# GpSimd's scan products in one instruction per state, a softplus that runs tile by tile, and a front loaded and projected in two k halves

## The chip, the cores and the metric

The kernel runs on all 8 cores of one Trainium2 chip. Each core does one batch entry's half: 4 batch entries, 2 halves of 256 tokens. Nothing is exchanged between the cores. The time is the device time of the slowest core in microseconds, as a median of several executions.

## The reference

The input `x` is 4 x 512 x 512, the context 4 x 512 x 256. Two layers, each a cross part and a feed-forward part, are added to `x` through gates:

```
x = x + tanh(g) * mamba(ctx, z = layernorm(x))           # 1
x = x + tanh(g) * bitnet_ffn(layernorm(x))               # 2
x = x + tanh(g) * rope_cross_attention(layernorm(x), ctx)# 3
x = x + tanh(g) * quantised_linear(layernorm(x))         # 4
```

The change touches part 1 and some loads beside it:

```
x  = in_proj_w @ ctx                      # 512 channels, 512 steps
u  = silu(causal_conv4(x) + conv_b)
dt_lo, B, C = x_proj_w @ u                # 16, 16, 16 rows
delta = softplus(dt_proj_w @ dt_lo + dt_proj_b)
for each of 16 states n, along the steps t:
    state[n] = state[n] * exp(delta * A[n]) + delta * u * B[n]
    y       += C[n] * state[n]
y = (y + D * u) * silu(z)
```

## The kernel before

A core keeps channels on the 128 partitions, in `ET` = 4 tiles of 128 channels (512 in all), and the steps along the row. It computes the 512 steps of the first stages for both halves of the sequence, but runs the recurrence itself only over its own 256 steps. What the earlier 256 steps leave in each state is got without a scan: `to_end` holds the sum of `delta` from each earlier step to the end, `reach` = exp(A * `to_end`), and a small product with the rows of B gives the state at the start (`weigh_rows`, `dot_rows`, `copy_dots`, `move_dots`, `copy_starts`).

The order of the work is written out by hand, engine by engine; semaphores tie the engines. In order of time:

- **Loads.** SP's queue issues every load in program order (L306 to L315 and on): the small constants `packed`, the context and `w_in`, `w_xdt`, the context and `w_k` for the keys, the identity, then half of the gate weight, `x_all`, the rest of the gate weight and half of the up weight. The B and C rows go to HBM after `dtlo` is there (L324) and come back broadcast over the partitions (`load_rows`, L321).
- **In-projection and convolution.** TensorE multiplies each of the four channel tiles over two k halves (L418; fp32 products appear as two instructions in the trace). ScalarE does the last tap (L784), VectorE the other three (L1051), ScalarE the SiLU (L788). TensorE then does two key projections (L401), the x-projection over four tiles (L426), a third key projection, the four step projections (L431), and the fourth.
- **Softplus.** ScalarE does |v| for four tiles (L813), exp for four (L816), ln for four (L819). VectorE takes max(v, 0) (L1063) and adds (L1073); after each it sums backwards into `to_end` (L1078). The driving term `du` = `delta` * `u` is made for the core's own steps by VectorE (L1079) and for the earlier steps by GpSimd (L1421), from a `u` that GpSimd masked (L1412).
- **Scans.** For each state n: ScalarE makes exp(A delta) into PSUM (`decay_step`, L840) and `reach` of state n + 3 (`decay_to_end`, L828). GpSimd makes `dbu` = `du` * B (`drive`, L1431) and `prod` = state * C (`weigh_states`, L1439), each in two instructions of two channel tiles. VectorE runs four scans (L1139). TensorE adds `prod` up (`sum_states`, L476). Two buffers of `dbu`, `hs` and `prod` alternate by n.
- **Weights on the side.** While the scans run, the ternary weights are made in chunks of 2048 columns: a sum of magnitudes and a rounding on ScalarE (L766, L771), a cut and a floor on VectorE (L1116, L1122). `act_work` and `dve_work` give each piece a place by k = 4n + e.
- After the scans come gating, the feed-forward part, attention and the last linear layer, with code that the change leaves alone.

## Time and profile before

| | us |
|---|---|
| median of 3 runs (322.49 to 323.56) | 322.88 |
| the profiled execution's own time | 322.46 |
| its span, slowest core (core 5) | 320.4 |
| TensorE busy | 259.2 |
| VectorE busy | 247.5 |
| ScalarE busy | 197.2 |
| GpSimd busy | 143.4 |
| span of the 8 cores | 315.2 to 320.4 |

The profile comes from one execution and shows the slowest core. Its times start at the core's first instruction; the execution's own time has some 2 us around the span. Busy shares are averages over stages with different limits, so a stage is read from its own stretch and from which wait ends last there. PE is TensorE, DVE VectorE, ACT ScalarE, POOL GpSimd, SPq the DMA queue of SP. [...]

### The profile page before, as it was taken

Reading aid. Unit: us, or ns where it says so; the run is one execution under the profiler, and the core shown is the slowest. Engines: PE = TensorE matmul, PEld = TensorE weight load, DVE = VectorE, ACT = ScalarE, POOL = GpSimd, SP = SyncE. Lnnn points to the kernel's source line nnn. Section 1 sums busy time; section 2 is a strip of 40 time slices with the busy share of each in tenths; the row PEclk is TensorE's granted clock in tenths of the full one; section 3 lists DMA queues with packets and bytes.
Section 4 is the critical chain, followed back from the end, with each engine's and each line's share of the span. In section 5 each row is a group of like instructions: output and inputs, shape, how many; then the busy total and the mean of one; then the engine's idle time right before and its main releaser. Section 6 shows DMA issues by size and latency. Waiting matters only on the chain.

```text
span 320.4 us, 4629 instructions; the slowest of 8 cores (315.2 to 320.4 us)
## 1 busy us (share of the span) xinstructions
PE 259.2 (81%) x1630; PEld 141.7 (44%) x1630; DVE 247.5 (77%) x425; ACT 197.2 (62%) x304; POOL 143.4 (45%) x142
## 2 busy tenths in 40 slices
PE   4899536596548867979869969898878999999995
PEld 1344224354225444534359748544422444445441
DVE  3295797788998999889898899624768888866574
ACT  4163969999869999999723110545413666685321
POOL 0009376789978999993204971000121111110010
PEclk9698975677995997899979979999995999999999
DMA  6999588000799933000425510294421210000001
GB/s 144 335 319 316 178 190 214 8 0 2 258 170 266 265 93 134 0 1 0 86 104 92 97 20 1 47 208 75 142 60 47 54 30 1 4 1 20 0 2 65
DMA packets 14075, 32.45 MB, mean 101 GB/s; under 512 B 2946, under 2 KB 3938, under 8 KB 13026
## 3 DMA queue, kind: packets, MB, share of 16 engines
q1 hardware_dynamic: 13476, 32.05, 37.4%
q8 instruction: 13, 0.21, 0.3%
q0 software_dynamic: 576, 0.10, 0.2%
q14 instruction: 10, 0.08, 0.1%
HBM read 26.70 MB, written 0.56 MB: 85 GB/s over the span
## 4 chain that ended last, share of the span: by engine, by line
PE 48%; DVE 26%; ACT 16%; issue 6%; DMA 2%; POOL 1%; DVEq 0%; SPq 0%; POOLq 0%
PE ps L672 6%; PE ps L706 6%; ACT work L828 5%; PE ps L652 4%; PE ps L558 4%; ACT ps L840 4%; PE ps L401 4%; ACT work L771 3%; PE ps L418 3%; DVE work L1312 2%; PE ps L476 2%; DMA shared<-in_w_in 2%; PE ps L579 2%; DVE work L1089 2%; PE ps L598 2%
## 5 line engine op out<-in xcount | busy, mean ns | idle before, releaser
L1312 DVE TENSOR_REDUCE work<-ps 128x1 f32<-128x512 f32 x64 | 41.6, 685 | 10.2 <-PE ps L652 10.0
L1139 DVE TENSOR_TENSOR_SCAN shared<-ps,rows_values,work 128x256 f32<-128x256 f32 x64 | 45.9, 737 | 1.7 <-ACT ps L840 1.7
L1439 POOL TENSOR_TENSOR rows_values<-shared,down 128x512 f32<-128x512 f32 x30 | 43.7, 1468 | 4.0 <-DVE shared L1139 3.8
L958 ACT ACTIVATE work<-ps 128x1024 f32<-128x1024 f32 x32 | 32.7, 1023 | 19.3 <-PE ps L706 18.9
L1431 POOL TENSOR_TENSOR work<-work,down 128x512 f32<-128x512 f32 x32 | 42.0, 1334 | 1.2 <-DVE work L1079 1.2
L476 PE MATMUL ps<-rows_values,ident_ones 128*128 128x512 f32 x64 | 34.2, 658 | 0.0
L456 PE MATMUL ps<-work,rows_t 128*32 128x128 f32 x256 | 12.1, 314 | 25.8 <-DVE work L1089 25.8
L828 ACT ACTIVATE work<-work,packed 128x256 f32<-128x256 f32 x64 | 31.4, 496 | 2.4 <-DVE work L1078 2.4
L840 ACT ACTIVATE ps<-work,packed 128x256 f32<-128x256 f32 x64 | 29.0, 460 | 5.2 <-DVE shared L1139 4.7
L652 PE MATMUL ps<-work 96*128 96x512 bf16 x64 | 26.9, 427 | 3.0 <-DVE work L1312 3.0
L1496 POOL DMA_DIRECT2D work<-work x16 | 8.1, 508 | 46.1 <-ACT work L943 40.7
L448 PE MATMUL ps<-ident_ones,work 128*128 128x128 f32 x128 | 23.9, 337 | 5.6 <-ACT work L828 5.6
L771 ACT ACTIVATE work<-work,packed,wrec 128x2048 f32<-128x2048 f32 x13 | 26.9, 2084 | 0.0
L397 PE MATMUL ps<-gate 128*128 128x512 bf16 x104 | 25.0, 394 | 1.2 <-DVE gate L986 1.2
L706 PE MATMUL ps<-work 98*128 98x256 bf16 x128 | 24.5, 284 | 0.0
L456 PEld LDWEIGHTS ps<-work,rows_t 128*32 128x32 f32 x256 | 6.9, 121 | 38.1 <-DVE work L1089 34.1
L1386 POOL TENSOR_SCALAR small<-small 128x1 f32<-128x1 f32 (+1 forms) x7 | 1.7, 236 | 46.4 <-DVE small L1016 46.3
L448 PEld LDWEIGHTS ps<-ident_ones,work 128*128 128x128 f32 x128 | 17.7, 171 | 10.5 <-ACT work L828 5.7
L672 PE MATMUL ps<-work,rows_values 128*32 128x256 f32 x256 | 20.5, 392 | 0.1
L1089 DVE TENSOR_TENSOR work<-ps,work 128x1024 f32<-128x1024 f32 x16 | 19.3, 1206 | 0.1
L579 PE MATMUL ps<-shared,work 128*128 128x256 f32 x64 | 16.0, 414 | 3.0 <-DVE work L1242 2.9
L1396 POOL TENSOR_TENSOR work<-work 128x512 f32<-128x512 f32 x4 | 5.1, 1267 | 28.7 <-DVE work L1038 28.7
(196 smaller groups left out, 519.9 us busy)
## 6 DMA issues: line engine op xcount, KB each, us to landing
work<-in_gate SPq DMA_DIRECT2D x2, 2048.0 KB, 19.8
work<-in_up SPq DMA_DIRECT2D x2, 2048.0 KB, 19.0
down<-rows_hbm SPq DMA_DIRECT2D x8, 512.0 KB, 8.7
work<-in_down SPq DMA_DIRECT2D x2, 2048.0 KB, 18.2
work<-work SPq DMA_DIRECT2D x48, 64.0 KB, 2.4
work<-work SPq DMA_DIRECT2D x46, 32.0 KB, 2.0
work<-in_ctx_kv SPq DMA_DIRECT2D x2, 512.0 KB, 7.1
work<-in_x_all SPq DMA_DIRECT2D x1, 1024.0 KB, 18.4
```

The lines of the kernel that those rows point to most:

```text
L448: last = tr(ps[:, MOVED_BANK + t, e * P:(e + 1) * P], reach[:, n % 2, e, t * P:(t + 1) * P], ident)
L476: mm(ps[:, e // 2, :], ident, pair, start=n == 0, stop=n == DS - 1).then_inc(ysum, 1)
L652: mm(ps[:, n_max % 2, :], qT[0:KROWS, h, t * P:(t + 1) * P], kT[0:KROWS, h, :], start=True, stop=True).then_inc(st_max, 1)
L672: last = mm(ps[row:row + 32, 6, 0:SQ], vx[:, kt, at:at + 32], pt[:, unit % 4, j, :], start=kt == 0, stop=kt == UNITS - 1)
L706: last = mm(ps[:, slot + j // 2, (j % 2) * SQ:(j % 2 + 1) * SQ], kT[0:KROWS + 2, QUAD * q + j, v * P:(v + 1) * P], qT[0:KROWS + 2, QUAD * ...
L771: f(raw_chunk(w, c), raw_chunk(w, c), ACT.Identity, bias=magic, scale=wrec[:, w:w + 1]).then_inc(w_rounded, 1)
L828: f(reach[:, n % 2, e, :], to_end[:, e, :], ACT.Exp, scale=a_neg[:, e, n:n + 1]).then_inc(reached, 1)
L840: f(decay(k), delta[:, 1, e, :], ACT.Exp, scale=a_neg[:, e, n:n + 1]).then_inc(da_ready, 1)
L1139: v.tensor_tensor_scan(hs[:, n % 2, e, :], decay(k), dbu[:, n % 2, e, :], starts[:, n % 2, e:e + 1], ALU.mult, ALU.add).then_inc(scan_done, 1)
L1312: v.tensor_reduce(mx[:, t, h:h + 1], ps[:, n_max % 2, :], AX.X, ALU.max).then_inc(max_done, 1)
L1431: g.tensor_tensor(dbu[:, n % 2, e:e + 2], du[:, 1, e:e + 2], spread(rows_of(n, 0)), ALU.mult).then_inc(dbu_done, 1)
L1439: g.tensor_tensor(prod[:, n % 2, e:e + 2], hs[:, n % 2, e:e + 2], spread(rows_of(n, 1)), ALU.mult).then_inc(prod_done, 1)
```

## The change

1. GpSimd's `drive` and `weigh_states` are one instruction of 128 x 1024 per state instead of two of 128 x 512. The semaphores `dbu_done` and `prod_done` count states.
2. The context and `w_in` are loaded in two k halves with a semaphore each; `packed` goes by ScalarE's queue; SP waits for the lower half before it issues the key loads. The in-projection does all four tiles with k = 0, then all with k = 1.
3. TensorE's key projections are cut up between the x-projection's tiles. `w_x` is laid out so that the `dt_lo` rows stand in all four groups of 32 partitions; each step projection contracts 32 rows, and the bias is a product with a row of ones, done ahead (L446, L451 of the changed kernel).
4. Softplus runs tile by tile on ScalarE and VectorE; max(v, 0) and the sum are one VectorE instruction from PSUM. `du` is made by VectorE for both halves, tile by tile; the mask moves onto the rows of B.
5. ScalarE's tables are loaded by hand: three of the automatic loads of the front go.
6. The sums of the gate weight's chunks 0 and 1 stand behind all four first decays (before: chunk 0 during the first `decay_to_end`, chunks 1 and 2 between the second and third decay); chunks 2 and 3 at k = 1 and 5. The gate's roundings, cuts and floors move 1 to 3 places back.
7. The second half of the gate weight and the first of the up weight are issued after the B and C rows.

```diff
+XDBL_BANK, STEP_BANK, DUT_BANK, BT_BANK = 3, 4, 6, 5
...
-        TOTAL_AT = (1, 8, 14)
+        TOTAL_AT = (2, 8, 14)
...
-        GATE_EARLY = 3
+        GATE_EARLY = 2
...
-        spread_work(act_work, "sum", GATE, (1,), GATE_EARLY)
-        spread_work(act_work, "round", GATE, (9, 12, 14, 17))
+        spread_work(act_work, "sum", GATE, (1, 5), GATE_EARLY)
+        spread_work(act_work, "round", GATE, (12, 14, 16, 18))
...
-        spread_work(dve_work, "cut", GATE, (11, 14, 17, 20))
-        spread_work(dve_work, "floor", GATE, (15, 22))
+        spread_work(dve_work, "cut", GATE, (14, 17, 19, 22))
+        spread_work(dve_work, "floor", GATE, (18, 25))
...
-            return row.unsqueeze(1).broadcast_to([P, 2, SQ])
+            return row.unsqueeze(1).broadcast_to([P, ET, SQ])
...
-            sp.dma_start(packed[:], d["packed"]).then_inc(packed_loaded, 16)
-            load(ctx_scan, "ctx_scan", scan_ctx_loaded)
-            load(w_in, "w_in", scan_ctx_loaded)
-            sp.dma_start(w_xdt, d["w_xdt"]).then_inc(wxdt_loaded, 16)
+            for k, done in enumerate((scan_lower_loaded, scan_upper_loaded)):
+                rows = slice(k * P, (k + 1) * P)
+                sp.dma_start(ctx_scan[:, k, :], d["ctx_scan"][rows]).then_inc(done, 16)
+                sp.dma_start(w_in[:, k, :], d["w_in"][rows]).then_inc(done, 16)
+            sp.wait_ge(scan_lower_loaded, 32)
             load(ctx_kv, "ctx_kv", keys_loaded)
             load(w_k, "w_k", keys_loaded)
+            sp.dma_start(w_xdt, d["w_xdt"]).then_inc(wxdt_loaded, 16)
             sp.dma_start(ident_ones[:], d["ident_ones"]).then_inc(ident_loaded, 16)
+            load(x_all, "x_all", x_all_loaded)
             load_piece(GATE, 0)
-            load(x_all, "x_all", x_all_loaded)
-            load_piece(GATE, 1)
-            load_piece(UP, 0)
...
             load_rows(0)
+            load_piece(GATE, 1)
             load_rows(1)
+            load_piece(UP, 0)
...
-            keep_warm(0, 11)
-            pe.wait_ge(scan_ctx_loaded, 32)
+            keep_warm(0, 14)
+            for k, loaded in enumerate((scan_lower_loaded, scan_upper_loaded)):
+                pe.wait_ge(loaded, 32)
+                for e in range(ET):
+                    last = mm(ps[:, 4 + e, :], w_in[:, k, e * P:(e + 1) * P], ctx_scan[:, k, :], start=k == 0, stop=k == 1)
+                    if k:
+                        last.then_inc(inproj, 1)
...
+            project_step(0)
+            project_half(1, 0)
+            project_step(1)
+            project_half(1, 1).then_inc(kproj, 1)
+            project_step(2)
+            project_half(2, 0)
+            project_step(3).then_inc(xdbl_ready, 1)
             for e in range(ET):
+                rows = slice(32 * e, 32 * (e + 1))
+                mm(ps[:, STEP_BANK + e, :], w_db[rows, :], ones[rows, 0:1].broadcast_to([32, S]), start=True, stop=False)
+            project_half(2, 1).then_inc(kproj, 1)
             pe.wait_ge(dtlo_ready, 1)
             for e in range(ET):
-                mm(ps[:, 4 + (e + 1) % ET, :], w_dt[:, e * P:(e + 1) * P], dtlo, start=True, stop=True).then_inc(dt_ps, 1)
+                rows = slice(32 * e, 32 * (e + 1))
+                mm(ps[:, STEP_BANK + e, :], w_dt[rows, :], dtlo[rows, :], start=False, stop=True).then_inc(dt_ps, 1)
...
-            f(exp_one, one, ACT.Exp)
+            nc.scalar.preload_act_table_set("natural_log_exp_and_others")
+            f(a_neg, a_neg, ACT.Exp).then_inc(set_up, 1)
...
+            step_abs(0)
+            step_exp(0)
+            step_abs(1)
+            step_log(0)
+            step_exp(1)
+            step_abs(2)
+            step_log(1)
+            step_exp(2)
+            decay_to_end(0, 0)
...
             for e in range(ET):
                 decay_step(0, e)
-                if e == 1:
-                    for c in range(1, GATE_EARLY):
-                        sum_chunk(GATE, c)
+            for c in range(GATE_EARLY):
+                sum_chunk(GATE, c)
...
+                stt(delta[:, :, e, :], both(ps[:, STEP_BANK + e, :]), 0.0, both(ab[:, e, :]), ALU.max, ALU.add).then_inc(delta_ready, 1)
...
+            def inputs_of(e):
+                tt(du[:, :, e, :], delta[:, :, e, :], u[:, :, e, :], ALU.mult).then_inc(du_ready, 1)
...
-                for e in range(0, ET, 2):
-                    g.tensor_tensor(dbu[:, n % 2, e:e + 2], du[:, 1, e:e + 2], spread(rows_of(n, 0)), ALU.mult).then_inc(dbu_done, 1)
+                pool.wait_ge(du_ready, ET)
+                g.tensor_tensor(dbu[:, n % 2], du[:, 1], spread(rows_of(n, 0)), ALU.mult).then_inc(dbu_done, 1)
...
-                for e in range(0, ET, 2):
-                    pool.wait_ge(scan_done, ET * n + e + 2)
-                    g.tensor_tensor(prod[:, n % 2, e:e + 2], hs[:, n % 2, e:e + 2], spread(rows_of(n, 1)), ALU.mult).then_inc(prod_done, 1)
+                pool.wait_ge(scan_done, ET * (n + 1))
+                g.tensor_tensor(prod[:, n % 2], hs[:, n % 2], spread(rows_of(n, 1)), ALU.mult).then_inc(prod_done, 1)
```

The order on ScalarE from the copy of the x-projection (`dtlo`) to the first gate sum. Before, |v|, exp and ln go over all four tiles each:

```order
L810 ACTIVATE work<-ps 128x512
L813 ACTIVATE work<-ps,packed 128x512 x4
L816 ACTIVATE work<-work 128x512 x4
L819 ACT_TABLE_LOAD
L819 ACTIVATE work<-work,packed 128x512 x4
L828 ACT_TABLE_LOAD
L828 ACTIVATE work<-work,packed 128x256 x2
L766 ACTIVATE gate,wsum<-work 128x2048
```

In the changed kernel (L848 is |v|, L852 exp, L856 ln, L864 `decay_to_end`):

```order
L844 ACTIVATE work<-ps 128x512 [waits xdbl_ready]
L848 ACTIVATE work<-ps 128x512 [waits dt_ps]
L852 ACTIVATE work<-work 128x512 [waits sp_abs]
L848 ACTIVATE work<-ps 128x512 [waits dt_ps]
L856 ACTIVATE work<-work,packed 128x512 [waits a_step]
L852 ACTIVATE work<-work 128x512 [waits sp_abs]
L848 ACTIVATE work<-ps 128x512 [waits dt_ps]
L856 ACTIVATE work<-work,packed 128x512 [waits a_step]
L852 ACTIVATE work<-work 128x512 [waits sp_abs]
L864 ACTIVATE work<-work,packed 128x256 [waits reach_ready]
```

The three functions of a tile now follow one another, no table load stands between them, and the first `decay_to_end` comes ahead of the fourth tile's |v|.

The order on ScalarE around the first state's four decays (L840 before, L876 now), the gate's sums (L766, now L798) and the third state's `decay_to_end` (L828, now L864). Before:

```order
L840 ACTIVATE ps<-work,packed 128x256 x2
L766 ACTIVATE gate,wsum<-work 128x2048 x2
L840 ACTIVATE ps<-work,packed 128x256 x2
L828 ACTIVATE work<-work,packed 128x256
L780 ACTIVATE work<-work 128x512
```

Now:

```order
L876 ACTIVATE ps<-work,packed 128x256 [waits rowsT_ready] x2
L876 ACTIVATE ps<-work,packed 128x256 [waits k_rest] x2
L798 ACTIVATE gate,wsum<-work 128x2048 [waits raw_loaded_gate0] x2
L864 ACTIVATE work<-work,packed 128x256 [waits moved]
L812 ACTIVATE work<-work 128x512 [waits k_rest]
```

The two sums stood between the second and the third decay; they now stand behind the fourth, ahead of the third state's `decay_to_end` and of the first `split_mid` (L780, now L812).

The order on GpSimd from the driving terms of states 0 and 1 to the first product. Before:

```order
L1421 TENSOR_TENSOR work<-work 128x256 x4
L1431 TENSOR_TENSOR work<-work,down 128x512 x4
L1400 TENSOR_TENSOR work<-work 128x512
L1439 TENSOR_TENSOR rows_values<-shared,down 128x512 x2
L1431 TENSOR_TENSOR work<-work,down 128x512 x2
```

Now:

```order
L1486 TENSOR_TENSOR work<-work,down 128x1024 x2
L1463 TENSOR_TENSOR work<-work 128x512
L1493 TENSOR_TENSOR rows_values<-shared,down 128x1024
L1486 TENSOR_TENSOR work<-work,down 128x1024
```

Every product is one instruction of 1024 columns, and the four of L1421 are gone from this engine.

## Rows read from the trace of the kernel before

**Rows 1.** Stages of core 5: us, busy of PE, PEld, DVE, ACT, POOL; clock; DMA.
```profile
0.00:51.00 51.00, 35.94 (x93) 16.58 (x93) 32.66 (x63) 29.55 (x49) 20.12 (x25) 0.82 0.85 241
51.00:100.30 49.30, 30.60 (x223) 19.62 (x224) 43.53 (x64) 44.77 (x80) 41.40 (x31) 0.78 0.46 128
100.30:151.00 50.70, 42.45 (x261) 23.60 (x259) 46.31 (x80) 50.22 (x83) 45.20 (x35) 0.91 0.32 90
```
**Rows 2.** Timeline of PE, front: start, us, engine, line, out<-in, count, idle before.
```profile
9.04 9.61 PE L418 MATMUL ps<-work,shared 128*128 128x512 f32 x16 [4.03 <-DMA shared<-in_w_in]
22.27 4.38 PE L426 MATMUL ps<-work,shared 128*128 128x512 f32 x8
28.57 4.38 PE L431 MATMUL ps<-work,shared 128*128 128x512 f32 x8
...
69.30 0.64 PE L456 MATMUL ps<-work,rows_t 128*32 128x128 f32 x16
```
**Rows 3.** Timeline of DVE: convolution, softplus, driving term, transposed copy.
```profile
13.77 9.07 DVE L1051 SCALAR_TENSOR_TENSOR work<-ps,packed,work 128x511 f32<-128x511 f32 x12 [7.80 <-ACT work L784]
37.37 0.69 DVE L1035 TENSOR_TENSOR work<-ps,cos 128x512 f32<-128x512 f32 x1 [2.10 <-PE ps L401]
41.27 0.67 DVE L1073 TENSOR_TENSOR work<-work 128x512 f32<-128x512 f32 x1
41.97 0.69 DVE L1078 TENSOR_TENSOR_SCAN work<-work 128x255 f32<-128x255 f32 x1
46.56 1.68 DVE L1079 TENSOR_TENSOR work<-work 128x1024 f32<-128x1024 f32 x1
49.67 1.22 DVE L1081 COPY work<-ps 128x1024 f32<-128x1024 f32 x1 [1.43 <-PE ps L492]
```
**Rows 4.** Timeline of ACT: x-projection's copy, softplus.
```profile
26.68 0.60 ACT L810 ACTIVATE work<-ps 128x512 f32<-128x512 f32 x1 [1.67 <-PE ps L426]
29.83 0.69 ACT L813 ACTIVATE work<-ps,packed 128x512 f32<-128x512 f32 x1 [2.55 <-PE ps L431]
...
33.57 2.18 ACT L816 ACTIVATE work<-work 128x512 f32<-128x512 f32 x4
35.77 1.28 ACT L819 ACT_TABLE_LOAD   x1
37.06 2.56 ACT L819 ACTIVATE work<-work,packed 128x512 f32<-128x512 f32 x4
```
**Rows 5.** DMA issues, from issue to landing.
```profile
rows_hbm<-work SPq DMA_DIRECT2D x1, 32.0 KB, 9.9
```
**Rows 6.** Timeline of ACT: a gate sum beside the first decays.
```profile
51.80 1.89 ACT L766 ACTIVATE gate<-work 128x2048 bf16<-128x2048 f32 x1
...
55.98 0.88 ACT L840 ACTIVATE ps<-work,packed 128x256 f32<-128x256 f32 x2 [0.29 <-DVE work L1043]
```
**Rows 7.** Timeline of POOL: the first products, and two beside a cut.
```profile
57.88 1.16 POOL L1400 TENSOR_TENSOR work<-work 128x512 bf16<-128x512 f32 x1 [4.61 <-ACT work L780]
59.00 1.28 POOL L1439 TENSOR_TENSOR rows_values<-shared,down 128x512 f32<-128x512 f32 x1
60.54 1.27 POOL L1439 TENSOR_TENSOR rows_values<-shared,down 128x512 f32<-128x512 f32 x1 [0.27 <-DVE shared L1139]
...
72.31 3.49 POOL L1439 TENSOR_TENSOR rows_values<-shared,down 128x512 f32<-128x512 f32 x2
...
143.47 2.49 POOL L1439 TENSOR_TENSOR rows_values<-shared,down 128x512 f32<-128x512 f32 x2
```
**Rows 8.** VectorE's cuts: durations of L1116, min/median/max, by weight.
```profile
L1116 DVE TENSOR_SCALAR gate<-work x4: 1302/1750/2210, 72.5 to 90.8; 128x2048 bf16<-128x2048 f32 x4
L1116 DVE TENSOR_SCALAR down<-work x4: 1219/1220/1227, 158.8 to 166.7; 128x2048 bf16<-128x2048 f32 x4
```
**Rows 9.** Groups of the page: POOL's products and ACT's decays, with idle before.
```profile
L1439 POOL TENSOR_TENSOR rows_values<-shared,down 128x512 f32<-128x512 f32 x30 | 43.7, 1468 | 4.0 <-DVE shared L1139 3.8
L840 ACT ACTIVATE ps<-work,packed 128x256 f32<-128x256 f32 x64 | 29.0, 460 | 5.2 <-DVE shared L1139 4.7
```

190 lines of the change are left out of this document (103 added, 87 removed).

## The prediction

> **What bounds the kernel now.** I read the stages first, then the engines' timelines in the front, then GpSimd, VectorE and ScalarE in the scans. The profiled execution took 322.46 us, its span is 320.4 us, and the median shown is 322.88 us, 0.42 us above it. The sum is made on the execution and then moved to the median. The change touches the first 151 us.
>
> In the front, to 51 us, no engine is full: TensorE has 35.9 of 51 us, VectorE 32.7, ScalarE 29.6 [rows 1]. It is a chain. TensorE waits 4.03 us for `w_in` and starts at 9.04; its 16 instructions take 9.61 us [rows 2]. The convolution fills VectorE from 13.77 to 22.84 [rows 3]. The x-projection starts at 22.27, behind two key projections, and ends at 26.65 [rows 2]. Then comes softplus, in three sweeps over four tiles, to `du` at 48.24 and the transposed copy of the driving term (L1081), which ends at 50.89 [rows 3, 4]. I call this end T0, since all of the scans hang on it.
>
> In the scans three engines are near their limit at once. From 51 to 100.3 us VectorE is busy 43.5 of 49.3 us, ScalarE 44.8, GpSimd 41.4; from 100.3 to 151 ScalarE has 50.2 of 50.7 [rows 1]. GpSimd waits only 4.0 us in all for scans before its 30 products (L1439), ScalarE 4.7 us before its decays [rows 9]. Whoever is late here is not forgiven.
>
> **The front, step by step.**
> - Loads: 512 KB instead of 1024 KB must be there for the first product. Between no gain (9.04) and the end of half the wait for `w_in` at about 6, I take 6. The first finished tile now needs ten instructions instead of four, since all four tiles' k = 0 come first: 6.0 us at the mean pitch of 9.61 / 16 = 0.60 [rows 2]; I take 5.0, since the wait of 4 us ahead of them, after which the clock was low, is halved. With 0.9 us for ScalarE's tap the convolution starts at 11.9 (bounds 11 and 13.8) instead of 13.77 and ends at 21.0, 9.07 us long as before: 1.8 us gained.
> - x-projection: three of its four tiles are done while the convolution runs. Behind the last SiLU one product of two instructions is left, at the 4.38 / 8 = 0.55 us pitch of [rows 2] 1.1 us. `xdbl` is there at 22.9 instead of 26.65. ScalarE has by then a table load of 1.28 us [rows 4] behind the last SiLU, so `dtlo` ends near 23.8 instead of 27.28: 3.5 us gained so far.
> - Step projections: before, 4.38 us for eight instructions [rows 2], behind a key projection. Now four products contract 32 rows each, in different row groups. The trace has no such form; the nearest is L456, with 32 columns in each group, 16 instructions in 0.64 us [rows 2]: these overlap. The bounds are 1.1 us (all at once) and 4.4 us (one after another), for the bias and again for the steps. I take the first, by the nearest row. All four step banks are then ready at about 26.4.
> - Softplus: the first tile takes 0.69 + 2.18 / 4 + 2.56 / 4 = 1.9 us on ScalarE [rows 4], to 28.6. Two table loads of 1.28 us (L819 and L828) are gone. From there VectorE sets the pace: per tile a sum from PSUM at 9.07 / 12 = 0.76, a backward sum of 0.69 and a driving term of 0.67 us [rows 3], 8.5 us for four; one key rotation stands between, 1.4 us (twice its first instruction of 0.69 [rows 3], since the two that follow have half the columns), and the B rows 0.2. That is 10.1 us and 38.7; with some 0.6 us of handovers 39.3.
> - Then two transposes and the copy of 1.22 us [rows 3]: T0 = 41.3 to 41.5 instead of 50.89, **9.5 us earlier**. From both sides: 7 (row groups one after another, clock low) to 11.
> - The B and C rows took 9.9 us to HBM [rows 5] behind 5 MB of weights. With those moved behind them they are no longer near the path. GpSimd's masks and its four driving terms go with them; they were hidden.
>
> **The scans, counted from T0.**
> - ScalarE's order. Before, two gate sums ran from 51.80 until 0.29 us ahead of 55.98, 3.9 us [rows 6], exactly in the time in which decays 3 and 4 waited for bank 2, which VectorE frees only after its first scan. Now ScalarE idles there and does the two sums behind. The third state's `decay_to_end`, the first `split_mid` and the decays of state 1 all come 3.9 us later. GpSimd already waited 4.61 us for that `split_mid` before its first product [rows 7], and the scans of state 1 need the decays. **3.9 us lost.** The fourth gate sum, at k = 5, adds 1.95 us to ScalarE; I cost it at nothing, since ScalarE had 4.7 us of waits for scans [rows 9] that take it up. If that cover is gone it costs 2.0.
> - Whole products. GpSimd's pitch is 2.49 / 2 = 1.25 us for 512 columns [rows 7]. The trace has no tensor product of 1024 columns. It costs between 1.25 (all of it a fixed share) and 2.54 us (two full durations of 1.27 [rows 7]); I take 2.49, since a pair already runs back to back. So nothing is gained, and the handover is coarser: the first half of a product ran at 59.00 while scan 4 was still out, the second at 60.54 after it [rows 7]. Now all 2.49 us begin after scan 4. Where GpSimd is the late one this costs nothing; where VectorE is, up to 1.25 us.
> - The port. A cut on VectorE takes 1.22 us alone and 1.30 to 2.21 beside GpSimd [rows 8]; the pair of products beside that at 72.31 took 3.49 instead of 2.49 [rows 7]. So each waits for the other's instruction to end. [...]
> - I walked states 2 to 6, where four cuts and two floors of the gate lie, with these pitches: VectorE waits for the port up to 2.49 us where it waited up to 1.0, and the sixth state's product begins 1.4 us later than by ScalarE's 3.9 alone. Later states are paced by GpSimd as before, at 5 us each. **1.4 us lost**; bounds 0, and 16 x 1.25 = 20 if every state paid the half.
> - Behind the scans nothing moves but a table load that waited beside a long gap.
>
> Sum: 322.46 - 9.5 + 3.9 + 1.4 = 318.3; on the median's scale, 318.7 us.
>
> **The rivals.**
> - *Slower: every state pays the half.* GpSimd's product of state n - 1 and driving term of n + 1 form a ring with the scans. If VectorE is the late one in most states, as from 72 to 100 us, where it is near full [rows 1], each hands over 1.25 us late: 14 states cost 17.5 us instead of 1.4, 322.88 - 9.5 + 3.9 + 17.5 = 334.8. It decides from 5.6 us of handover loss on, that is from five states. For it: the 0.27 us wait at 60.54 [rows 7] shows a state in which VectorE was late. Against: of 30 products few waited, 3.8 us in all [rows 9], so GpSimd is mostly the late one. Chance 0.13.
> - *The front's gain is eaten.* The row groups run one after another, the clock stays low, and the sum at k = 5 counts: front 7.5, scans 3.9 + 1.4 + 2.0: 322.7. Chance 0.1.
> - *Cheaper whole products.* If an instruction on GpSimd has a fixed share of 0.15 us, 31 pairs give back 4.6 us where GpSimd paces, say half of it beside ScalarE's bound: about 316; with the front at its best besides, 313. For it: nothing in the rows, since pairs pitch at 1.25. Chance 0.22. [...]
> - *The first load is not earlier*, as the halves share the same engines: 1.8 us less, 320.4. This lies inside the forecast's own range.
>
> **How the numbers follow.** The forecast, front 8 to 11 and scans 3.5 to 7, has 0.55, and gives 315.5 to 321.5; its middle is 318.7. Cheaper products 0.22 (313 to 316), the eaten front 0.1 (321.5 to 324), the slow ring 0.13 (above 324). The range 313.5 to 323 leaves out the ring and a little at the other end. About 0.3%, 1.0 us, is what a measurement of this kernel can tell from no change. Faster by more: 0.55 + 0.22 + a part of the eaten front, 0.79. Within it 0.07. Slower 0.14, the ring and the rest of the eaten front.
>
> **What the changed profile would show.** In-projection from about 6 us; the x-projection's last instruction by 23; the four step projections (L451) overlapping within about 1.2 us; no table load between |v| and ln; the copy of the transposed driving term (L1144) ending at 41 to 42. ScalarE idle for 3 us before the third decay (L876) and two gate sums (L798) behind. GpSimd's products (L1493) at about 2.5 us, their waits for scans above 4 us in all, and cuts (L1179) of up to 3.7 us. The distance from T0 to the end of the last product, 95.1 us before (50.89 to 145.96), at about 100. The prediction is wrong in its core if that distance is below 97 or above 104, or if T0 is later than 44.

## The result and the profile after

| | before | after |
|---|---|---|
| median, us | 323.25 (20 runs) | 319.46 (20 runs) |
| span of the slowest core, profiled | 320.4 | 317.2 (core 2) |
| T0, profiled core; median of 8 | 50.9; 49.7 | 40.9; 40.5 |
| T0 to the end of the last product, median of 8 | 94.7 | 101.9 |
| span, median of 8 | 319.6 | 316.6 |

The ratio is 0.9889, with a 95% interval of 0.9864 to 0.9913: faster by 1.1%. The forecast was 318.7 in a range of 313.5 to 323. T0 is the end of the copy of the transposed driving term, as in the prediction, and the last product is GpSimd's for state 14. The front gives 10.0 us on the profiled cores (core 5 before, core 2 after); the scans take 7.0 back. In some executions two or more cores have a lower mean clock and run longer (of the changed kernel, two cores with 0.84 and 321 us in one, four with 0.76 to 0.78 and 333.9 to 338.2 us in another); ratios leave out those that this makes clearly slower, and of a profile with it only the other cores are read.

The page of the changed kernel on core 2, its span, its TensorE row and three groups (busy, mean ns, idle before):

```profile
span 317.2 us, 4606 instructions; the slowest of 8 cores (315.5 to 317.2 us)
...
PE 258.4 (81%) x1641; PEld 140.5 (44%) x1641; DVE 246.0 (78%) x424; ACT 191.6 (60%) x299; POOL 126.9 (40%) x103
...
L1493 POOL TENSOR_TENSOR rows_values<-shared,down 128x1024 f32<-128x1024 f32 x15 | 37.3, 2485 | 15.4 <-DVE shared L1202 15.4
L1486 POOL TENSOR_TENSOR work<-work,down 128x1024 f32<-128x1024 f32 x16 | 38.7, 2419 | 3.8 <-DVE work L1125 3.8
...
L876 ACT ACTIVATE ps<-work,packed 128x256 f32<-128x256 f32 x64 | 29.1, 462 | 9.2 <-DVE shared L1202 5.3
```

Against [rows 9], GpSimd's waits for scans before a product went from 4.0 to 15.4 us, while its products themselves take less in all (37.3 instead of 43.7 us). ScalarE's idle time before the decays went from 5.2 to 9.2.

TensorE in the front, timeline of core 2:

```profile
1.18 4.97 PE L401 MATMUL ps<-gate 128*128 128x512 bf16 x14 [1.18 <-DVE gate L1035]
5.99 7.03 PE L422 MATMUL ps<-work,shared 128*128 128x512 f32 x16
...
21.00 1.13 PE L431 MATMUL ps<-work,shared 128*128 128x512 f32 x2 [0.20 <-ACT work L820]
22.05 1.14 PE L446 MATMUL ps<-ident_ones,shared 32*128 32x512 f32 x8
23.13 1.13 PE L427 MATMUL ps<-work 128*128 128x512 f32 x2
24.18 1.14 PE L451 MATMUL ps<-work,shared 32*128 32x512 f32 x8
...
34.02 3.62 PE L413 MATMUL ps<-ident_ones,work 128*128 128x128 f32 x16
37.44 1.06 PE L469 MATMUL ps<-ident_ones,work 128*128 128x128 f32 x4
```

The in-projection begins at 5.99 instead of 9.04 and takes 7.03 us instead of 9.61 [rows 2]. The last two instructions of the x-projection end at 22.13. L446 is the bias and L451 the step projection: eight instructions in 1.14 us each, where the step projections took 4.38 [rows 2]. Half a key projection (L427) stands between the two. Sixteen small transposes (L413) take 3.62 us, and those of the driving term (L469) begin only behind them.

ScalarE, core 2: the x-projection's copy, the first tile's |v| and ln, then the first state's decays and the two sums.

```profile
22.42 0.58 ACT L844 ACTIVATE work<-ps 128x512 f32<-128x512 f32 x1
25.34 0.60 ACT L848 ACTIVATE work<-ps 128x512 f32<-128x512 f32 x1 [2.34 <-PE ps L451]
...
26.98 0.71 ACT L856 ACTIVATE work<-work,packed 128x512 f32<-128x512 f32 x1
...
41.20 0.88 ACT L876 ACTIVATE ps<-work,packed 128x256 f32<-128x256 f32 x2
45.99 0.87 ACT L876 ACTIVATE ps<-work,packed 128x256 f32<-128x256 f32 x2 [3.91 <-DVE work L1090]
46.81 1.89 ACT L798 ACTIVATE gate<-work 128x2048 bf16<-128x2048 f32 x1
...
48.70 1.89 ACT L798 ACTIVATE gate<-work 128x2048 bf16<-128x2048 f32 x1
...
50.99 0.61 ACT L812 ACTIVATE work<-work 128x512 bf16<-128x512 f32 x1
```

ScalarE idles 3.91 us before the third decay; the sums run behind it, and the first `split_mid` (L812) starts only at 50.99.

VectorE, core 2: convolution, first sum and backward sum, transposed copy, and a copy that waits in the scans.

```profile
11.29 8.99 DVE L1098 SCALAR_TENSOR_TENSOR work<-ps,packed,work 128x511 f32<-128x511 f32 x12 [3.86 <-ACT work L816]
...
27.73 0.69 DVE L1116 SCALAR_TENSOR_TENSOR work<-ps,work 128x512 f32<-128x512 f32 x1 [0.76 <-ACT work L856]
28.45 0.69 DVE L1122 TENSOR_TENSOR_SCAN work<-work 128x255 f32<-128x255 f32 x1
...
39.69 1.23 DVE L1144 COPY work<-ps 128x1024 f32<-128x1024 f32 x1 [2.21 <-PE ps L469]
...
54.83 0.16 DVE L1162 COPY rows_values<-ps 128x4 f32<-128x4 f32 x1 [4.79 <-PE ps L490]
```

T0 is the end of the row at 39.69, 40.92. The 2.21 us before it go to transposes on TensorE. In the scans the chain of state 1 stands still for 4.79 us.

GpSimd, core 2: driving terms, the first product, and two products beside cuts; behind it VectorE's cuts in the same stretch.

```profile
37.62 4.66 POOL L1486 TENSOR_TENSOR work<-work,down 128x1024 f32<-128x1024 f32 x2 [3.85 <-DVE work L1125]
51.68 1.15 POOL L1463 TENSOR_TENSOR work<-work 128x512 bf16<-128x512 f32 x1 [9.39 <-ACT work L812]
52.79 2.35 POOL L1493 TENSOR_TENSOR rows_values<-shared,down 128x1024 f32<-128x1024 f32 x1
...
75.91 2.36 POOL L1486 TENSOR_TENSOR work<-work,down 128x1024 f32<-128x1024 f32 x1
82.00 3.19 POOL L1493 TENSOR_TENSOR rows_values<-shared,down 128x1024 f32<-128x1024 f32 x1 [3.73 <-DVE shared L1202]
```

```profile
76.01 3.35 DVE L1179 TENSOR_SCALAR gate<-work 128x2048 bf16<-128x2048 f32 x1
...
81.78 1.20 DVE L1179 TENSOR_SCALAR gate<-work 128x2048 bf16<-128x2048 f32 x1
```

The wait of 9.39 us for the `split_mid` of ScalarE comes before the first product at 52.79. At 76.01 a cut is issued just after GpSimd took up a driving term of 2.36 us, and takes 3.35 us instead of 1.20. At 82.00 it is the product that stands behind a cut: 3.19 instead of 2.36. The durations of the cuts on the gate (min/median/max):

```profile
L1179 DVE TENSOR_SCALAR gate<-work x4: 1195/1642/3345, 70.5 to 87.5; 128x2048 bf16<-128x2048 f32 x4
```

Before, the longest was 2.21 us [rows 8].

### The profile page after: what moved, and what is told of

It is laid out like the page before. It is cut to its first block, busy times and chain, and to the rows that moved or that the text cites. A ratio compares the mean times of both kernels' runs of the same rounds, so it can differ in the third digit from the quotient of the medians.

```text
span 317.2 us, 4606 instructions; the slowest of 8 cores (315.5 to 317.2 us)
## 1 busy us (share of the span) xinstructions
PE 258.4 (81%) x1641; PEld 140.5 (44%) x1641; DVE 246.0 (78%) x424; ACT 191.6 (60%) x299; POOL 126.9 (40%) x103
## 4 chain that ended last, share of the span: by engine, by line
PE 45%; DVE 30%; POOL 11%; ACT 7%; issue 5%; POOLq 0%; DVEq 0%
PE ps L704 6%; PE ps L738 6%; POOL rows_values L1493 4%; PE ps L684 4%; PE ps L504 4%; PE ps L401 3%; POOL work L1486 3%; DVE shared L1202 3%; DVE work L1098 3%; DVE work L1375 2%; PE ps L462 2%; PE ps L611 2%; PE ps L484 2%; PE ps L630 2%; DVE work L1152 2%
## 5 line engine op out<-in xcount | busy, mean ns | idle before, releaser
L1493 POOL TENSOR_TENSOR rows_values<-shared,down 128x1024 f32<-128x1024 f32 x15 | 37.3, 2485 | 15.4 <-DVE shared L1202 15.4
L1486 POOL TENSOR_TENSOR work<-work,down 128x1024 f32<-128x1024 f32 x16 | 38.7, 2419 | 3.8 <-DVE work L1125 3.8
L504 PE MATMUL ps<-rows_values,ident_ones 128*128 128x512 f32 x64 | 36.2, 694 | 0.0
L876 ACT ACTIVATE ps<-work,packed 128x256 f32<-128x256 f32 x64 | 29.1, 462 | 9.2 <-DVE shared L1202 5.3
L864 ACT ACTIVATE work<-work,packed 128x256 f32<-128x256 f32 x64 | 31.4, 497 | 2.9 <-DVE work L1122 2.9
L462 PE MATMUL ps<-ident_ones,work 128*128 128x128 f32 x128 | 24.9, 343 | 4.7 <-ACT work L864 2.8
L401 PE MATMUL ps<-gate 128*128 128x512 bf16 x107 | 26.2, 399 | 1.2 <-DVE gate L1035 1.2
L1549 POOL DMA_DIRECT2D work<-work x16 | 8.1, 508 | 46.3 <-ACT work L992 41.2
L484 PEld LDWEIGHTS ps<-work,rows_t 128*32 128x32 f32 x256 | 7.2, 124 | 40.9 <-DVE work L1152 36.5
L1449 POOL TENSOR_SCALAR small<-small 128x1 f32<-128x1 f32 (+1 forms) x7 | 1.6, 226 | 46.5 <-DVE small L1063 46.4
L738 PEld LDWEIGHTS ps<-work 98*128 98x128 bf16 x128 | 10.5, 101 | 17.2 <-issue 12.2
L504 PEld LDWEIGHTS ps<-rows_values,ident_ones 128*128 128x128 f32 x64 | 13.5, 228 | 10.3 <-issue 9.4
## 6 DMA issues: line engine op xcount, KB each, us to landing
work<-in_gate SPq DMA_DIRECT2D x2, 2048.0 KB, 15.5
```

The source lines that it names most:

```text
L401: mm(ps[:, bank, :], gate16[:, 0, 0:P], gate16[:, 0, 0:512], start=True, stop=True)
L462: last = tr(ps[:, MOVED_BANK + t, e * P:(e + 1) * P], reach[:, n % 2, e, t * P:(t + 1) * P], ident)
L504: mm(ps[:, e // 2, :], ident, pair, start=n == 0, stop=n == DS - 1).then_inc(ysum, 1)
L738: last = mm(ps[:, slot + j // 2, (j % 2) * SQ:(j % 2 + 1) * SQ], kT[0:KROWS + 2, QUAD * q + j, v * P:(v + 1) * P], qT[0:KROWS + 2, QUAD * ...
L864: f(reach[:, n % 2, e, :], to_end[:, e, :], ACT.Exp, scale=a_neg[:, e, n:n + 1]).then_inc(reached, 1)
L1486: g.tensor_tensor(dbu[:, n % 2], du[:, 1], spread(rows_of(n, 0)), ALU.mult).then_inc(dbu_done, 1)
```

## The experiments

Where ScalarE, GpSimd and VectorE stand in each other's way, the time of the slowest core says less than two lengths that every core has: T0, and from T0 to the end of the last product ("the distance"). Both are given as medians over the eight cores of the profiled execution, so each result stands on eight cores and one execution. Within one execution the distances of the cores lie up to 3.2 us apart, so a difference below some 1 us between two medians says little. Where a code cut is shortened, "..." marks it. The ratio is to the kernel before, on the same chip.

| kernel | ratio (95%) | T0 | distance | GpSimd's waits for scans |
|---|---|---|---|---|
| before | 1 | 49.7 | 94.7 | 3.6 |
| changed | 0.9889 (0.9864 to 0.9913) | 40.5 | 101.9 | 15.3 |
| products in halves | 0.9824 (0.980 to 0.9849) | 40.4 | 96.4 | 1.0 |
| sums between decays | 0.980 (0.9771 to 0.9829) | 40.5 | 98.0 | 15.5 |
| both | 0.9682 (0.966 to 0.9703) | 40.7 | 94.1 | 3.1 |
| before, whole products | 1.0082 (1.0061 to 1.0103) | 49.7 | 97.3 | 13.4 |
| halves, whole handover | 0.9827 (0.978 to 0.9874) | 40.8 | 98.7 | 3.8 |
| both, one sum moved up | 0.9663 (0.961 to 0.9715) | 40.6 | 94.1 | 3.1 |
| one load, tile by tile | 0.9875 (0.9843 to 0.9908) | 41.1 | 101.4 | 15.3 |
| softplus in sweeps | 0.9944 (0.990 to 0.9989) | 43.0 (cores 0 to 3) | 101.3 (cores 0 to 3) | 15.2 |
| weights ahead of the rows | 0.9997 (0.9962 to 1.0032) | 40.6 | 104.1 | 14.7 |
| keys ahead of the x-projection | 0.9894 (0.984 to 0.9949) | 41.9 | 101.8 | 15.3 |
| before, longer warm-up | 0.9856 (0.983 to 0.9882) | 47.4 | 93.6 | 1.5 |

### What the scans lose

**The changed kernel with its products in halves again.**

```diff
-                pool.wait_ge(scan_done, ET * (n + 1))
-                g.tensor_tensor(prod[:, n % 2], hs[:, n % 2], spread(rows_of(n, 1)), ALU.mult).then_inc(prod_done, 1)
+                for e in range(0, ET, 2):
+                    pool.wait_ge(scan_done, ET * n + e + 2)
+                    g.tensor_tensor(prod[:, n % 2, e:e + 2], hs[:, n % 2, e:e + 2], spread(rows_of(n, 1)), ALU.mult).then_inc(prod_done, 1)
```

`drive` likewise, and the counts that wait for them.

> The changed kernel with GpSimd's products back in halves of 512 columns; all else stays. T0 is the end of the copy of the transposed driving term, 40.9 us in the changed kernel, and the last product of state 14 ends 102.1 us after it (95.1 before the change). Theory A (the sums' order costs 3.9 us of that, whole products the rest): the distance falls by 2 to 3 us to about 99.5, the time to about 317. Rival B (the slow ring, whole products cost most of it): distance 97 or less, time 314.5 or less. Rival C (whole products pay: 2.36 us instead of 2.50 each): time 320 or more.

The distance fell by 5.5 us, from 101.9 to 96.4, and GpSimd's waits from 15.3 to 1.0. By the distance that is rival B. Its time of 314.5 was not reached: the median is 317.75. Six cores had spans of 311.0 to 311.6, the two slowest, 4 and 5, 315.9 and 316.1. Stretches of 3 us on core 5 (busy of PE, PEld, DVE, ACT, POOL; granted clock, where 1.00 is full speed; DMA share, GB/s):

```profile
130.00:133.00 3.00, 1.35 (x18) 0.38 (x16) 2.64 (x5) 3.00 (x5) 3.00 (x3) 1.00 0.00 0
133.00:136.00 3.00, 2.12 (x5) 1.37 (x6) 2.19 (x6) 2.98 (x8) 3.00 (x4) 0.56 0.01 3
136.00:139.00 3.00, 3.00 (x5) 1.20 (x4) 2.33 (x6) 2.99 (x5) 2.19 (x2) 0.50 0.00 0
```

From 133 to 139 us the granted clock of its TensorE was 0.56 and 0.50, and the distance there is 97.3; core 0 kept 1.00 in the corresponding stretch. There four of the sums over the states (L504) took 3.62 us on core 5 against 1.88 on core 0, and eight instructions of a projection (L405) 4.70 against 3.60. That is 2.8 of the 4.5 us between the two spans. In each of five executions of this kernel two to four cores had spans of 314 to 316 us like these, and the time is that of the slowest.

**The changed kernel with its two sums between the second and the third decay**, as before the change.

```diff
-            for c in range(GATE_EARLY):
-                sum_chunk(GATE, c)
+                if e == 1:
+                    for c in range(GATE_EARLY):
+                        sum_chunk(GATE, c)
```

> The changed kernel with the gate's first two sums back between the second and third of the first four decays; products stay whole. Theory A: the first product of GpSimd starts 3.9 us earlier, at about 49, the distance from T0 to the last product's end falls by 3 to 4 us to about 98.5, time about 315.8. Rival B: the 3.9 us are taken back by VectorE's waits for the port and for whole driving terms further on: distance 101 or more, time 318.5 or more.

ScalarE, core 2, decays (L876) and sums (L798):

```profile
41.38 0.89 ACT L876 ACTIVATE ps<-work,packed 128x256 f32<-128x256 f32 x2
42.18 1.91 ACT L798 ACTIVATE gate<-work 128x2048 bf16<-128x2048 f32 x1
...
44.08 1.91 ACT L798 ACTIVATE gate<-work 128x2048 bf16<-128x2048 f32 x1
...
46.27 0.87 ACT L876 ACTIVATE ps<-work,packed 128x256 f32<-128x256 f32 x2 [0.20 <-DVE work L1091]
```

GpSimd's first product on this core:

```profile
50.41 2.36 POOL L1494 TENSOR_TENSOR rows_values<-shared,down 128x1024 f32<-128x1024 f32 x1 [1.07 <-DVE shared L1203]
```

The sums fill the wait that was 3.91 us; 0.20 is left. The distance fell by 3.9 us at the median, with the cores between 96.4 and 98.5. The way there was not quite the expected one: the first product starts 2.4 us earlier (50.41 instead of 52.79) and not 3.9, as it now waits 1.07 us for a scan, and the rest is gained further on. The ratio went from 0.9889 to 0.980, on another chip.

**Both edits.**

> The changed kernel with both put back: products in halves and the sums between the decays. Theory A: the two savings add, distance about 96, time 313 to 314. Rival B: the same as e1 within 0.5 us. Rival C: slower than e2.

The distance is 94.1, that of the kernel before (94.7), and T0 stays at 40.7. At 312.8 us, where the kernel before took 322.9 beside it, it beats both kernels. Alone the edits gave 5.5 and 3.9, together 7.8. So the two losses make each other larger: the late sums cost 3.9 us beside whole products and 2.3 beside halves (96.4 against 94.1), and whole products 5.5 beside late sums and 3.9 without. The 1.6 us between these is less than the spread of the cores in this run (92.8 to 95.3), and why the losses should grow together was not looked into.

**The kernel before with whole products and nothing else.**

> The kernel before with whole products alone. Theory A: 2 to 3 us slower than before, ratio 1.006 to 1.009. Rival B: 5 us slower or more, ratio above 1.015. Rival C (whole products pay by 0.14 us each where GpSimd paces): ratio 0.99 to 1.00.

It is slower, 1.0082, with the distance 2.6 us longer. So whole products cost 2.6 us in the kernel before, 3.9 where the sums stand between the decays (98.0 against 94.1), and 5.5 in the changed kernel.

**Halves, but handed over whole**: both halves wait for all four scans, and both must be done for the next. The cut shows the difference to the kernel with halves.

```diff
-                    pool.wait_ge(scan_done, ET * n + e + 2)
+                pool.wait_ge(scan_done, ET * (n + 1))
...
-                    dve.wait_ge(dbu_done, 2 * n + e // 2 + 1)
+                    dve.wait_ge(dbu_done, 2 * (n + 1))
```

> The changed kernel with GpSimd's products in halves of 512 columns, but with the handovers of whole products: the first half waits for all four scans, and VectorE and TensorE wait for both halves. e1 (halves and their own handovers) cut the distance from T0 to the last product's end from 102.1 to 97.3 us. Theory P (the port: a longer instruction blocks VectorE's cuts and floors longer): the short instructions alone bring it back, distance 98 or less. Theory H (the handover: products begin after the fourth scan): distance 101 or more, and, since two halves take 2.50 instead of 2.36 us, up to 104.

Neither theory's distance came out: 98.7 lies between 96.4 (halves) and 101.9 (whole). Taken in this order, the handover is 2.2 us of the 5.5, and the length of one instruction 3.3.

That the length tells because a cut waits for the end of GpSimd's instruction is argued, and the trace bears it out in part. The gate's cuts and floors took 9.0 us in all on core 2 instead of 12.2, and their longest cut 1.6 to 1.95 us over the eight cores instead of 3.35. But the cuts of the up weight didn't get shorter: the longest took 3.7 us on four cores, where the changed kernel has 2.0 to 3.1. The kernel with both edits shows how, on core 0:

```profile
101.32 4.42 DVE L1180 TENSOR_SCALAR up<-work 128x2048 bf16<-128x2048 f32 x1
```

GpSimd ran three halves back to back, from 100.92 to 104.66, and the cut ended at 105.74, 1.1 us behind the last of them. So this cut didn't get in between three short instructions that followed one another without a gap. For all cuts and floors of gate and up before 140 us, the time above 1.2 us each came to 6.6 us in the changed kernel, 4.3 here and 3.2 with plain halves, as medians of the cores. That leaves about 1 of the 3.3 us open.

**Both edits, and the gate sum of k = 5 put into ScalarE's wait for the step projections.**

```diff
-        spread_work(act_work, "sum", GATE, (1, 5), GATE_EARLY)
+        spread_work(act_work, "sum", GATE, (1,), GATE_EARLY)
...
+            sum_chunk(GATE, 0)
```

> e3 (halves, two sums between the first decays) with one gate sum more taken out of the scans: the first goes into ScalarE's wait of the softplus (between the fourth ln and the third decay to the end), so none is left at k = 5. Theory: ScalarE paces part of the scans in e3 (VectorE waits 3.1 us for its decays), so distance 94.0 falls by 1 to 2 us, T0 within 0.3 of 40.9, time 311 to 312. Rival (GpSimd paces, the fourth sum is free): time equal to e3 within 0.5 us.

The distance is the same 94.1 and the time 313.2, so the rival came true. In this kernel, with both losses undone, the sum at k = 5 costs nothing that can be measured; in the changed kernel it was not tried. A last kernel put the gate's roundings, cuts and floors back to the places of the kernel before:

> e7 (halves, three gate sums out of the scans) with the places of the gate's scale, roundings, cuts and floors as before the change. Theory: the table was moved back only because the sums came later; cuts keep their number and their wait for the port, so distance within 0.7 us of e7's 93.9 and time within 1 us. Rival (earlier cuts meet VectorE while it waits for ScalarE, so they cost less): distance 1 us shorter or more.

There is no ratio for it. In its profile cores 0 to 3, which kept a mean clock above 0.90, had distances of 94.0 to 95.9, median 94.9, against 94.1. This decides neither for the theory nor for a gain by the later places.

### Where the front's gain is from

**One load, tile by tile**: both halves awaited first, then k = 0 and 1 of each tile.

```diff
-            sp.wait_ge(scan_lower_loaded, 32)
...
-            for k, loaded in enumerate((scan_lower_loaded, scan_upper_loaded)):
-                pe.wait_ge(loaded, 32)
-                for e in range(ET):
+            pe.wait_ge(scan_lower_loaded, 32)
+            pe.wait_ge(scan_upper_loaded, 32)
+            for e in range(ET):
+                for k in range(2):
```

> The changed kernel in whose front TensorE waits for both k halves and projects tile by tile as before, and SP does not wait between the loads. Theory (the halves give 1.8 us, now measured at 2.5 at the convolution's start, 11.29 instead of 13.77): the first product starts at 8 to 9 us, the convolution at 12 to 13.8, T0 1.5 to 2.5 us later than 40.9, time 1 to 2.5 us longer. Rival (the convolution is not on the path, since other work of VectorE and the table load follow it): T0 within 0.7 us.

TensorE and VectorE of core 2:

```profile
1.18 6.07 PE L400 MATMUL ps<-gate 128*128 128x512 bf16 x14 [1.18 <-DVE gate L1034]
7.97 7.11 PE L422 MATMUL ps<-work,shared 128*128 128x512 f32 x16 [0.72 <-DMA shared<-in_w_in]
...
21.78 1.02 PE L430 MATMUL ps<-work,shared 128*128 128x512 f32 x2
```

```profile
10.78 8.99 DVE L1097 SCALAR_TENSOR_TENSOR work<-ps,packed,work 128x511 f32<-128x511 f32 x12 [2.94 <-ACT work L815]
```

The first product is 2 us later than in the changed kernel (7.97 against 5.99), and yet, against the theory, the convolution starts 0.5 us earlier (10.78 against 11.29), since its first tile needs four instructions and not ten. Only the last tile of the x-projection is later (21.78 against 21.00), since TensorE now paces. T0 is 0.6 us later and the ratio the same: the two k halves are worth 0.6 us, not the 1.5 to 2.5 expected. The 16 products took 7.10 or 7.11 us on all eight cores, though TensorE idled up to 2.94 us ahead of them.

**Softplus in three sweeps** on ScalarE, all else as changed.

```diff
-            step_abs(0)
-            step_exp(0)
-            step_abs(1)
-            step_log(0)
...
+            for e in range(ET):
+                step_abs(e)
+            for e in range(ET):
+                step_exp(e)
+            for e in range(ET):
+                step_log(e)
```

> The changed kernel with ScalarE's softplus back in sweeps (magnitude of four tiles, then exp, then ln), tables and all else as changed. Theory: the first ln ends some 2.8 us later (30.5 instead of 27.7), and since VectorE then has all of its 10 us ahead, T0 comes 2 to 2.8 us later and the time is 2 us longer. Rival (the gain is that of the two table loads and the row groups, not of the order): T0 within 0.7 us.

Read on cores 0 to 3 (mean clock 0.90 to 0.91; 0.84 on the others), T0 is 42.4 to 43.5, median 43.0, 2.5 us later than in the changed kernel, as the theory said. The tables stay as changed in this run, so this is the order alone.

**The gate's and the up weight's loads ahead of the B and C rows.**

```diff
             load_piece(GATE, 0)
+            load_piece(GATE, 1)
+            load_piece(UP, 0)
...
             load_rows(0)
-            load_piece(GATE, 1)
             load_rows(1)
-            load_piece(UP, 0)
```

> The changed kernel with the second half of the gate weight and the first of the up weight issued ahead of the B and C rows, as before the change. The rows' write to HBM took 9.9 us behind the weights before and takes 1.5 us now. Theory (the new order is needed, since the driving term is now ready at 37.6 instead of 48.3): the rows are written only at about 33 and broadcast at about 40 to 45; GpSimd's first driving term, at 37.6 now, waits for them, and the first scan, at 44.6 now, comes up to 3 us later; time 0 to 3 us longer. Rival (the weights have landed by then in either order, the queue is shared fairly): first driving term within 0.5 us of 37.6, time equal.

GpSimd, core 2:

```profile
43.63 4.64 POOL L1486 TENSOR_TENSOR work<-work,down 128x1024 f32<-128x1024 f32 x2 [9.22 <-DMA down<-rows_hbm]
```

T0 doesn't move, but the first driving terms stand 9.22 us idle for the rows and start at 43.63 instead of 37.62. The rows' way to HBM takes 11.4 us here, 1.5 in the changed kernel, 9.9 before [rows 5]. The first scan then starts at 46.06 and not at 44.63, the distance is 2.2 us longer, and the whole gain of the change is gone (0.9997, where the next kernel, on the same chip, has 0.9894).

**Two key projections ahead of the whole x-projection.**

```diff
             project(0, ctx_kv, w_k, 2, 0, kproj)
+            project(1, ctx_kv, w_k, 2, 1, kproj)
...
             project_step(0)
-            project_half(1, 0)
             project_step(1)
-            project_half(1, 1).then_inc(kproj, 1)
             project_step(2)
-            project_half(2, 0)
             project_step(3).then_inc(xdbl_ready, 1)
+            project_half(2, 0)
```

> The changed kernel with two key projections ahead of all four tiles of the x-projection again, and both halves of the third ahead of the bias products' end. Theory (TensorE is not the limit here any more, as the in-projection ends at 13.0 instead of 18.6): the x-projection ends within 0.3 us of 22.1, T0 within 1 us of 40.9, time equal within 1 us. Rival (the interleaving is what brought the x-projection forward): its end 1.5 us later or more, T0 1.5 us later.

The last x-projection ended at 22.10 on core 2, as before the edit (22.13). But a second half of a key projection now stands behind it, in the way of the step projections, which end 0.84 us later, at 26.16. T0 is 1.4 us later, so neither the theory (within 1 us) nor the rival's reason (a later x-projection) held. The ratio's interval takes in that of the changed kernel.

### The clock in the front

The cores of the kernel before differed in T0 by 5.4 us (46.5 to 51.9), those of the changed one by 0.6. Five stretches of core 5 before the change (same columns as above) and one of core 7:

```profile
3.00:6.00 3.00, 2.01 (x8) 0.61 (x6) 2.56 (x14) 1.63 (x4) 0.00 (x0) 1.00 0.93 168
6.00:9.00 3.00, 0.00 (x0) 0.00 (x0) 0.00 (x0) 0.54 (x4) 0.00 (x0) 0.70 0.96 306
9.00:12.00 3.00, 2.96 (x4) 1.41 (x5) 0.00 (x0) 0.00 (x0) 0.00 (x0) 0.50 1.01 334
12.00:15.00 3.00, 3.00 (x5) 1.16 (x5) 1.20 (x2) 0.78 (x1) 0.00 (x0) 0.66 1.08 329
...
30.00:33.00 3.00, 3.00 (x8) 1.01 (x6) 3.00 (x6) 1.91 (x4) 3.00 (x4) 0.81 0.91 300
```

```profile
9.00:12.00 3.00, 3.00 (x9) 1.32 (x8) 1.47 (x2) 1.47 (x2) 0.00 (x0) 1.00 1.09 307
```

TensorE of core 7 in the kernel before:

```profile
1.18 4.76 PE L397 MATMUL ps<-gate 128*128 128x512 bf16 x11 [1.18 <-DVE gate L986]
7.57 7.13 PE L418 MATMUL ps<-work,shared 128*128 128x512 f32 x16 [1.63 <-DMA shared<-in_w_in]
```

On core 5 TensorE idled 4.03 us for `w_in` [rows 2] and the granted clock fell to 0.50; 1.00 shows again from 15 to 18 us. From 21 to 33 us it is 0.81, and there the x-projection and the step projections took 4.38 us each; at 1.00 the step projections took 3.60 on core 7. On core 7 the idle time was 1.63 us, the clock stayed at 1.00, the 16 products took 7.13 us and not 9.61, and T0 was 46.95. In the changed kernel they take 7.03 to 7.13 us on all eight cores, at 1.00 from 6 to 21 us. The change also issues 14 warm-up products instead of 11, which the list of its parts leaves out, so TensorE worked until its load was there. The last run takes up the clock alone, in the kernel before.

```diff
-            keep_warm(0, 11)
+            keep_warm(0, 22)
```

> The kernel before with 22 warm-up products instead of 11, nothing else: TensorE then has work until about 9 us, when w_in lands, instead of idling for 4.0 us. Theory (the clock is a part of the front's gain): on cores 0, 2 and 5 of the kernel before, TensorE waited 2.7 to 4.0 us, the granted clock fell to 0.50 and the 16 products took 8.8 to 9.8 us; on core 7 it waited 1.6 us, the clock stayed at 1.00, they took 7.1 us and T0 was 46.5 instead of 50.9. So here every core keeps 1.00, the 16 products take 7.1 us on all of them, T0 lies at 46 to 48.5 on all eight, the span of the slowest core falls by 2 to 3 us, ratio to the kernel before about 0.992. Rival (the spread of T0 over the cores has another cause, such as loads that land at different times): the 16 products take 7.1 us but the later work waits for w_xdt, the rows or another engine, T0 still spreads from 46.5 to 51 and the ratio is 0.998 to 1.002. A second rival: the extra products delay the first real one on the cores whose load lands early, by up to 1.4 us.

Core 3, whose load lands last:

```profile
1.18 6.61 PE L397 MATMUL ps<-gate 128*128 128x512 bf16 x22 [1.18 <-DVE gate L986]
9.32 7.13 PE L418 MATMUL ps<-work,shared 128*128 128x512 f32 x16 [1.53 <-DMA shared<-in_w_in]
...
24.88 3.60 PE L431 MATMUL ps<-work,shared 128*128 128x512 f32 x8
```

On the front the theory holds: 7.0 to 7.1 us at 1.00 on all eight cores, and T0 46.3 to 48.7, 2.4 us earlier at the median and 3.2 at the latest core. The slowest core's span is 317.9 us instead of 320.4, which is the 2 to 3 us expected.

The ratio of 0.9856 says more than that, and should not be taken at its word. The executions of the kernel before that it was taken against all had cores with a mean clock of 0.84, those of this kernel none below 0.89. Against the 322.9 us of the kernel before on the chip of the first four experiments, its 321.2 would be 0.995. So 11 more products of no use make the kernel before faster; by how much lies between 0.5% and 1.4%. The distance was 1.1 us shorter, for which no cause was looked for.

## Why the prediction was right, and where it was not

| term | predicted | measured |
|---|---|---|
| front, to T0 | -9.5 | -10.0 (profiled cores), -9.2 (medians) |
| sums behind the decays | +3.9 | +3.9 |
| whole products | +1.4 | +3.3 by what is left of the distance, +5.5 when taken away |
| sum at k = 5 | 0 | 0 (with both edits) |
| distance | about 100 | 102.1 (core 2) |
| time | 318.7 | 319.5 |

**Front: the sum held, one of its reasons didn't.** First product 6.0 (5.99 measured), convolution's end 21.0 (20.28), x-projection 22.9 (22.13), `dtlo` 23.8 (23.00), step banks 26.4 (25.32), first ln 28.6 (27.7), T0 41.4 (40.92). The row groups do overlap, in 1.14 us. But the 1.8 us up to the convolution were put down to half of the load being awaited. What the runs show is 0.6 us of T0 for the halves. What moved the convolution, beside an earlier load, is that TensorE keeps its clock (1.00 from 6 to 15 us on core 2, where core 5 before had 0.70, 0.50 and 0.66): 9.61 us of products became 7.03, and with one load and the same clock of 1.00 the convolution began earlier still (10.78). The prediction had the lower clock in a side clause ("I take 5.0") and gave the credit to the load. The later terms stood: the tile-wise softplus is 2.5 us, the key projections' order 1.4, the clock 2.4 at the median. With the halves that makes 6.9 of 9.2, if parts measured in different kernels may be added. The remaining 2.3 us is about what the row groups save on the step projections (3.60 us at a granted clock of 1.00 in the run above against 1.14). But two table loads of 1.28 us each (at 35.77 and 39.64 before) are gone as well, and VectorE does max(v, 0) and the sum in one instruction. No run told these apart.

**Front: the step from `du` to T0 was too short.** The prediction let two transposes and the copy follow the last `du`, 2.0 to 2.2 us; it took 3.4, from 37.48 to 40.92. All eight transposes of `du` stand behind the sixteen of L413, which end at 37.64, and with four others between them they end only at 39.65. TensorE had been nearly idle from 27 to 33 us (busy 0.55 of 6 us) and ran at 0.50 from 33 to 39. The sixteen took 3.62 us there, and 2.01 at 1.00 before the change. No run moved the transposes or kept the clock up there, so what either would give is open. Likewise no run moved the half of a key projection that stands ahead of the step projections (L427, 1.13 us), although `dtlo` is ready at 23.00.

**"No longer near the path".** That holds for the rows only by the new order of the loads. With the old order they are the path: 9.2 us of waiting, about 1% of the time. The prediction named that part of the change, but gave it no price.

**Sums: right in mechanism, and in size beside whole products.** 3.91 us of idle time before the third decay, 3.9 of distance when undone. Only 2.4 of this came by the first product, as was forecast for all of it, and beside halves the same edit gives 2.3. The sum at k = 5 is hidden, as costed.

**Whole products: half of the mechanism right, the term too small.** The step was "VectorE waits for the port up to 2.49 us ... later states are paced by GpSimd as before". The first part is there, as a wait for the end of GpSimd's instruction (a cut of 3.35 us; the forecast said up to 3.7). The second part is not: GpSimd waited for scans before nine products, 15.3 us in all, so VectorE was the late one in many states, with waits of 2 to 3.7 us that ended at 61, 82, 89, 97 and 114 us. That is a piece of the slow ring. It didn't come to the 17.5 us of that rival, but to 3.3 on top of the sums, or 5.5 by what the halves bring back. By the experiment with the whole handover 2.2 of the 5.5 are the handover and 3.3 the length, of which the cuts and floors show some 2.3 as less time above 1.2 us each. On core 2 the cut that was issued at 76.01 ended at 79.36, 1.09 us behind the driving term (75.91 + 2.36 = 78.27), and 3.35 us is about what was left of that term (2.3 us) plus most of the 1.20 that a cut takes alone. The product at 82.00 ended 2.21 us behind the cut (82.98), where one takes 2.36 alone. So each did wait for the other's instruction to end, as the prediction read from [rows 7] and [rows 8]. What it made of it, a wait that grows with the length of the instruction, from 1.0 to 2.49 us, didn't hold for every cut: with halves one of the up weight took 4.42 us.

**The rival of cheaper products had a true premise.** A whole product pitches at 2.32 us (52.79 to 55.10, 61.08 to 63.40) where the pair took 2.49 [rows 7]. That is 0.17 us for a pair, where the rival assumed 0.15. It brought no time, since it turned into waiting: the products for y are busy for 37.3 us instead of 43.7, and the waits ahead of them are 11.4 us longer.

**The range and the signs.** 319.5 lies in the forecast's own 315.5 to 321.5. The front is 0.5 us better than the sum and the scans are about 1.8 worse (7.0 or 7.2 instead of 5.3); that the total is within 0.8 us is in part luck, as these cancel. Inside the front, too, the convolution came 0.7 us earlier than forecast and the last step took 1.3 longer.

## What to carry to other kernels

The larger instruction saved 0.17 us of GpSimd's time against its pair (2.32 instead of 2.49). It also lengthened the handovers and most waits of the engine that works beside it, and the saved time came back as waiting of the same engine: then it was never on the path. Work that is moved out of a wait and behind the thing waited for can cost its whole duration (3.9 us here, 2.3 in the kernel with halves): put it back. Before crediting an earlier load, look at the granted clock behind the wait: cores of the same run that differ there (16 products in 9.61 us on core 5 and 7.13 on core 7) are a free experiment.

## What was not expected of the hardware

- TensorE idle for 2.25 to 4.03 us before the in-projection had the 16 products at 8.83 to 9.79 us on cores 0, 2, 3, 5 and 6 of the kernel before. 1.63 and 1.75 us idle left 7.13 on cores 7 and 1; with 1.46 us core 4 still took 8.61, and in the kernel with one load 2.94 us idle behind 14 warm-up products left 7.10. The granted clock from 9 to 12 us was 0.50 to 0.52 on cores 0, 2, 5 and 6 and 1.00 on core 7; for cores 3 and 4 the trace has no clock record before 13.7 and 10.5 us. So here the idle time alone didn't tell how long the products took.
- Four projections that contract 32 rows each in different row groups ran as eight instructions in 1.14 us; before, the step projections took 4.38 us for eight.
- One 128x1024 product on GpSimd pitched 0.17 us shorter than two of 128x512 (2.32 against 2.49).
- The 32 KB of rows took 9.9 us to HBM behind megabytes of loads on core 5 (9.8 to 13.9 over the cores); in two stores of 16 KB, 11.4 us behind them on core 2 (11.4 to 13.7) and 1.5 us ahead of them (1.5 to 1.6).
- A cut on VectorE waited through three GpSimd instructions of 1.25 us that followed one another closely (4.42 us instead of 1.20), longer than behind one of 2.36 us (3.35).
- With the same code, cores 4 and 5 of the kernel with halves had a granted clock of 0.50 from 133 to 140 us, at the end of the scans, and the others 1.00 there. Their spans were 4 to 5 us longer, of which rows at both levels show 2.8 us.
